# A decoder layer with routed experts: GpSimd's stores wait for the store two in front

**Profiler page.** The page is one execution under the profiler, slowest core; times in us unless marked ns, Lnnn a source line. Parts: engine busy times, 40 slices in busy tenths (PEclk is TensorE's granted clock), DMA queues, the critical chain, the costliest instruction groups (busy, mean ns, idle before and its releaser), DMA issues.

```text
span 298.1 us, 5226 instructions
## 1 busy us (share of the span) xinstructions
PE 224.9 (75%) x1836; PEld 165.7 (56%) x1836; DVE 207.9 (70%) x668; ACT 95.7 (32%) x154; POOL 134.6 (45%) x182
## 2 busy tenths in 40 slices
PE   8883596597889878879575114493989999996994
PEld 3662475486678667659344103242457776653883
DVE  3699999979989997988592671923045434851696
ACT  1444530522434545566245013010013333333000
POOL 2810767626114300226677767777204655672000
PEclk9999589699999999999979855599699999997798
DMA  6608979694084999923208999992599999931995
GB/s 203 206 0 110 104 111 167 97 125 87 0 108 71 291 399 382 355 95 127 94 33 254 278 270 283 285 260 59 104 208 214 242 263 211 269 112 58 388 387 175
DMA packets 36890, 55.78 MB, mean 187 GB/s; under 512 B 6556, under 2 KB 26790, under 8 KB 36864
## 3 DMA queue, kind: packets, MB, share of 16 engines
q1 hardware_dynamic: 31680, 47.75, 63.5%
q10 hardware_dynamic: 768, 3.54, 5.7%
q0 software_dynamic: 4416, 4.15, 4.9%
HBM read 32.93 MB, written 25.17 MB: 195 GB/s over the span
## 4 chain that ended last, share of the span: by engine, by line
PE 23%; POOL 18%; issue 11%; DVE 6%; another core or an unknown queue 3%; DMA 3%; ACT 2%; ACTq 0%; POOLq 0%; DVEq 0%
POOL slot_rows L996 15%; PE unit L644 5%; PE proj L663 4%; PE unit L704 3%; PE unit L630 2%; DMA arena<-slot_rows 2%; DVE arena L1168 2%; PE outp L653 1%; PE proj L704 1%; POOL rstd L897 1%; DMA slot_rows<-rows,arena 1%; PE unit L702 1%; DVE arena L1418 1%; PE gen L566 1%
## 5 line engine op out<-in xcount | busy, mean ns | idle before, releaser
L996 POOL DMA_INDIRECT slot_rows<-rows,arena x48 | 47.7, 994 | 23.2 <-issue 12.0
L1018 POOL DMA_INDIRECT expert_rows<-arena x28 | 28.6, 1020 | 32.7 <-ACT arena L870 26.8
L805 ACT ACTIVATE arena<-unit 128x1024 f32<-128x1024 f32 x24 | 24.6, 1025 | 42.7 <-PE unit L488 37.3
L1057 DVE MAX8 arena<-arena 128x8 f32<-128x256 f32 x80 | 30.6, 414 | 1.0 <-ACT arena L730 0.7
L1168 DVE TENSOR_REDUCE arena<-unit 128x4 f32<-128x1024 f32 (+1 forms) x24 | 28.9, 1212 | 3.2 <-PE unit L475 3.2
L488 PE MATMUL unit<-arena 128*128 128x256 bf16 (+1 forms) x128 | 29.3, 248 | 0.0
L1062 DVE MATCH_REPLACE8 arena<-arena 128x256 f32<-128x256 f32 x72 | 28.9, 408 | 0.0
L487 PE MATMUL unit<-arena,identb 128*128 128x128 bf16 x128 | 25.8, 222 | 0.0
L895 POOL TENSOR_SCALAR nmean<-mv 128x2 f32<-128x2 f32 x12 | 2.8, 237 | 45.7 <-DVE mv L1095 41.1
L486 PE MATMUL unit<-arena 96*128 96x128 bf16 (+1 forms) x96 | 22.2, 252 | 0.6 <-ACT arena L805 0.6
L475 PE MATMUL unit<-arena,identb 128*128 128x128 bf16 x128 | 20.9, 228 | 0.0
(11 more groups left out here) (221 smaller groups left out, 550.1 us busy)
## 6 DMA issues: line engine op xcount, KB each, us to landing
ring<-in_w_gu SPq DMA_DIRECT2D x16, 384.0 KB
expert_rows<-blank SPq DMA_DIRECT2D x8, 768.0 KB, 9.4
arena<-in_w_gu SPq DMA_DIRECT2D x16, 384.0 KB, 13.5
arena<-expert_rows SPq DMA_DIRECT2D x7, 768.0 KB, 9.2
slot_rows<-blank SPq DMA_DIRECT2D x1, 4608.0 KB, 17.4
arena<-slot_rows ACTq DMA_DIRECT2D x12, 288.0 KB
arena<-ring_dn SPq DMA_DIRECT2D x24, 128.0 KB, 4.4
ring_dn<-in_w_dn SPq DMA_DIRECT2D x16, 192.0 KB
```

What stands on the lines that cost most here:

```text
L805: act_fn(prob[:, n, :], unit_at((key, b)), ACT.Exp, scale=D ** -0.5).then_inc(unit_free((key, b)), 1)
L996: pool.indirect_dma_start(out=slot_dram, out_offset=bass.IndirectOffsetOnAxis(ap=place[:, t, k:k + 1], axis=0), in_=rows[:, t, :], in_offs ...
L1018: pool.indirect_dma_start(out=z_dram, out_offset=bass.IndirectOffsetOnAxis(ap=rowi[:, p:p + 1], axis=0), in_=yrow[:, p % NY, :], in_offset ...
L1057: last[i] = mark(v.max(best[:, i, :], simS[:, t + i, :] if r == 0 else work[:, i, :]))
```

**Starting point.**

| | before |
|---|---|
| median of three runs | 305.61 us |
| profiled execution, own time | 299.82 us |
| its span in the trace | 298.1 us |
| PE (TensorE) busy | 224.9 us, 75% |
| DVE (VectorE) busy | 207.9 us, 70% |
| POOL (GpSimd) busy | 134.6 us, 45% |
| ACT (ScalarE) busy | 95.7 us, 32% |
| L1018, the 28 stores | 28.6 us busy, 1020 ns each; idle before them 32.7 us |
| expert loop (TensorE), tail | 217 to 274 us, 274 to 298 us |

**Task.**

```python
# per token: the 6 best experts of 64, at most 48 tokens for one expert
buf = zeros((E, CAP + 1, H)).at[se, slot].set(x[tok])[:, :CAP]     # rows into slots
h = silu(einsum('ech,ehf->ecf', buf, w_gate)) * einsum('ech,ehf->ecf', buf, w_up)
out = einsum('ecf,efh->ech', h, w_down)
gathered = out[se, minimum(pos, CAP - 1)] * valid[:, None]
y = segment_sum(gathered * w[:, None], tok, num_segments=T)        # 6 rows per token
```

**Patch.** In `scatter`, the function that issues GpSimd's stores of the expert loop, a wait is added. Store p waits for the semaphore of store p - 2 (there are eight, one for each buffer, and each rises by 16 when a store lands). It holds for p = 2 to 23; NS is 28 and NY is 8.

```diff
             def scatter(p):
                 gp.wait_ge(y_free, p + 1)
+                if 2 <= p < NS - 4:
+                    gp.wait_ge(scattered[(p - 2) % NY], 16 * ((p - 2) // NY + 1))
                 pool.indirect_dma_start(out=z_dram, out_offset=bass.IndirectOffsetOnAxis(ap=rowi[:, p:p + 1], axis=0),
                                         in_=yrow[:, p % NY, :], in_offset=None, bounds_check=last_row,
                                         oob_is_err=False).then_inc(scattered[p % NY], 16)
```

**After the run.** The edit cost 6.7% of the run time.

| | before | after |
|---|---|---|
| median of ten runs each | 305.44 us | 320.35 us |
| ratio, 95% interval | | 1.0667 (1.0599 to 1.0734) |
| profiled execution, own time; span | 299.82; 298.1 us | 319.91; 318.2 us |
| first store begins; SyncE's read of all stored rows goes out | 224.98; 273.46 us | 227.35; 293.70 us |
| from that read to the end of the span | 24.6 us | 24.5 us |

The ratio and its interval leave disturbed runs out, which the two medians do not; the profiled executions differ by 20.1 us.

What follows compares the result with a forecast made beforehand. It took TensorE and full DMA engines to pace the expert loop, and after the change two stores per landing time. Sum: 305.6 + 16 (later last landing) - 4 (hidden by the tail) = 317.6, about 318 us, range 304.5 to 332.

Steps and rivals of the forecast that it cites:

- Pace under load: Expert loop, 225 to 262 us: two stores per 10 us landing, so about 9 begin where before 22 had.
- Pace without load: After 262 us: the other 19 stores at about 1.5 us each, TensorE's pace, take 28 us and end near 290.
- The tail that hides 4 us: End of kernel: the tail, where TensorE and the reads overlap, hides some 4 of the 16 us.
- The reading of ScalarE's idle time: Expert loop: ScalarE's 2.87 us standstill before 238.84 is where it first needs a store landed, begun at 224.98.
- the bound of 13.9 us: Expert loop under load: a store lands in at most 13.9 us, read from ScalarE's standstill before 238.84.
- the estimate below it: Expert loop under load: a landing takes 10 us, below 13.9 since other stores were in flight then.
- The rival: Expert loop: long landings are the stores' own backlog; two in flight land in about 3 us, giving about 303 us.

Runs made afterwards that it cites:

- early waits and breaks: Kernel before with the wait for stores 2 to 8 only, and stores 12, 16 and 20 waiting for the store just in front; ratio 1.0665 (1.0526 to 1.0804).
- the early waits alone: Kernel before with the two-in-front wait for stores 2 to 8 only; ratio 1.0625 (1.0482 to 1.0768) to the kernel before.

**Why the prediction was right, and which of its terms were not.**

The change made the kernel slower, as forecast: 320.35 against 305.44 us in the medians, a ratio of 1.0667 (1.0599 to 1.0734); 318 us had been forecast. The direction and the mechanism were right, and the closeness of the number was partly luck. The sum took 305.6 us for the kernel before and added 12 us; between the profiled executions (299.82 and 319.91 us) the change cost 20.1 us. So the cost was 8 us short (4 us in the tail, 1.9 us in the pace of the stores, 2.4 us ahead of the first one), and a base 5.8 us above the profiled execution made up for most of it. Ten runs of the kernel before spread from 298.1 to 314.1 us.

**The main cause** is that two stores in flight share a landing time of 6.2 to 10.5 us as long as the DMA engines are full of weights and slots. Between 225 and 262 us GpSimd began 9 stores in place of 22. From the first store to the read that needs all 28 landed, the time grew from 48.5 to 66.3 us, 17.9 of the 20.1 us by which the profiled spans differ. The other 2.4 us lie ahead of the first store (227.35 against 224.98 us), where TensorE's granted clock was 0.79 from 217 to 225 us, a mixture of its 1.2 and 2.4 GHz levels, against 1.00 before. In four of the five variants with such waits the first store began at 224.3 to 225.8 us, so this is not put down to the change (in the fifth it began at 236.4 us, in an execution that took 320.21 us where the median was 310.9; nothing else is read from that trace).

- **Pace under load: right.** The forecast took 10 us for a landing and got 9 stores by 262 us. Stores 2 to 6 took 9.9, 10.5, 8.9, 8.3 and 6.2 us, and store 0 at most 7.0. That the load of the other queues makes this time was shown by leaving the refills of the weights out: from store 2 to store 4 it then took GpSimd 5.0 us in place of 10.6, and the change cost 2.2% in place of 6.7%. That it isn't the backlog of the stores was shown by four in flight: 8.8 and 9.6 us for a landing, 17 stores by 262 us, and a cost of 3.3%. The page "DMA: Bandwidth & Descriptors" of the Trainium skill, section "SWDGE vs HWDGE vs iDMA", says that each DMA engine goes round-robin over its queues. This trace doesn't show such turns: from 246 to 251 us no packet of the stores in flight (begun at 244.94 and 246.87 us) moved, while the two other queues moved 298 and 101. What held the stores' packets back in that stretch stays open.
- **Pace without load: right.** 28 us had been forecast for the other 19 stores; the trace has 28.5 us from store 9 to store 27 (262.68 to 291.18). The reason was a little off: TensorE's 1.55 us a store was named, and it was the new wait itself, 2.36 us until a landing is seen plus 0.72 us, for two stores, and 1.28 us a store for the last four, which don't wait. The section "Anatomy of one DMA — SWDGE (gpsimd) path" of the same page gives such a DMA about 2.0 us plus its bytes / 436e3; for the 98 KB that a store brings at most (96 rows of 256 floats) this makes an estimate of 2.2 us, and the trace has 2.2 to 2.4 us for most of these stores. It hardly matters how full they are: all 28 bring 1.53 MB, 55 KB on average, and the store at 264.27 us, with less than 0.01 MB, landed after 2.2 us, where the one at 262.68 us took 2.4 us with 0.10 MB.
- **The tail that hides 4 us: wrong.** The forecast was 16 us more until the last landing less 4 us in the tail, a term that no row had shown. The tail hid nothing: from SyncE's read to the end it took 24.6 us before and 24.5 us after. The first rows arrive 4.6 and 4.5 us behind the read, and then VectorE's additions follow one another. TensorE's last sums, for which VectorE had waited 0.27 us before, were ready in time: these began 14.9 us later than before (289.05 against 274.20), as the last eviction did, for which 10 us had been forecast. In the run with early waits and breaks the last eviction came 7.8 us sooner (286.46 against 294.27 us), the read at nearly the same time, and the ratio did not fall (1.0665 against 1.0625). With 17.9 us in place of 16 and 0 in place of 4, and from the 299.8 us of the profiled execution, the sum would have been 317.7 us; the 2.4 us ahead of the first store make it 320.1, against 319.91 measured.
- **The reading of ScalarE's idle time: wrong, without harm.** The 2.87 us before 238.84 us were taken for a wait for store 0, which gave the bound of 13.9 us. The instruction after the gap, the silu (L855), waits for no store, and the 96 packets of stores 0 and 1 had all moved by 234 us. With the refills left out and a DMA share of 0.11 to 0.26 the same gaps were there, 3.9 and 4.0 us. The bound was only too wide, and the estimate below it did the work.
- **The rival** (landings late by the stores' own backlog, 303 us) fell with the same two runs.

The waits behind 262 us are hardly needed for the loss: with the wait for stores 2 to 8 alone the kernel took 1.0625 times the time before. Once 19 stores are left at 262 us, GpSimd's 1.28 us a store makes 24 us of them, so that the last landing could hardly come ahead of 289 us even with no further wait; it came at 292.05, and at 273.5 in the kernel before. In that run the other engines also stopped late in the loop. This made about 2 us of its loss: the last eviction came 2.2 us behind the read (294.27 against 292.05 us), and from the read to the end it took 26.8 us in place of 24.5.

**What to carry to other kernels.**

A wait for one's own store two in front sets a pace, number in flight over landing time. Take the landing time from the stretch where the wait falls: here about 2.4 us with idle DMA engines and 6.2 to 10.5 us with full ones, for stores of the same 48 packets. And ask for each delay what the end waits for: here the read behind the last landing, as long as the last eviction is done by then. Where the eviction came at most 0.1 us behind the read, the rest took 24.5 to 24.8 us; where it came 1.8, 2.2 and 3.5 us behind the read (four stores in flight, the early waits alone, no refills and no waits), it took 25.8, 26.8 and 27.8 us.

**What the runs showed of the hardware.**

Rows of back-to-back indirect stores of GpSimd often went with stops of other engines whose inputs were ready. In the kernel before ScalarE's silu stood still four times, until 238.84, 245.54, 252.20 and 258.85 us, each 0.5 to 0.9 us after the last of a row of four stores had ended (238.14, 244.62, 251.31, 258.34). The last of these stores and the silu behind it:

```profile
257.01 1.33 POOL L1018 DMA_INDIRECT expert_rows<-arena  x1 [0.30 <-issue]
```

```profile
258.85 0.33 ACT L855 ACTIVATE arena<-unit 128x192 f32<-128x192 f32 x1 [3.58 <-remote]
```

With nothing but the early waits a row of twelve stores ended at 276.45 us, TensorE was slow from 268.8 us, and ScalarE and VectorE stood until 278.4 us. With the early waits and a break of about 2 us after each four stores no engine stood like that (ScalarE at most 2.93 us, and for a result of TensorE); but the last row there, eight stores from 280.27 to 290.19 us, had no stop either, so the length of a row alone doesn't explain it. The profile calls the releaser "remote" and does not say what was held up; no run here tells whether it is the semaphores, the instructions or something else. It came with full DMA engines (share 1.03 from 254 to 262 us in the kernel before) and with nearly idle ones (0.11, with the refills left out). The end of GpSimd's row of 0.97 us says nothing on when a store lands, 2.2 to 10.5 us after its start; the page "Perfetto Trace Analysis" of the Trainium skill, section "Per-instruction lifecycle" (SWDGE, GPSIMD), has it that the profiler's row ends with the descriptors written and not with the data moved; the trace agrees, as every landing came after the row's end.
